# One copy of the cumulated sums to SBUF, and a later table of exp(A) stored from GpSimd's queue

## The diff under test

The sums are copied once from PSUM to an SBUF tile (`acum`, which takes the place of `m0`), and the first part, the subtraction and exp read that copy. `b_c(1)` waits for the copy instead of the subtraction. Exp is formed at the end of group 2 into the place of `w1`, and its 32 transfers are issued by GpSimd behind the 48 of the parts.

```diff
-        ecs = sb("pecs", [HEADS, NC, P], F32)
+        ecs, acum = w1[:, :].rearrange("p (c t) -> p c t", c=NC), m0
...
@@ sync
-                sp.wait_ge(s_ecs, 1)
-                for J in range(G):
-                    for r in range(2):
-                        for q in range(2):
-                            h = 16 * J + 8 * r + 4 * q
-                            sp.dma_start(ecs_dram[J, q, :, r, :, :].rearrange("c i t -> i c t"), ecs[h:h + UP, :, :])\
-                              .then_inc(s_ecst, 16)
...
@@ gpsimd, behind the stores of the parts
+                pool.wait_ge(s_ecs, 1)
+                for J in range(G):
+                    for r in range(2):
+                        for q in range(2):
+                            h = 16 * J + 8 * r + 4 * q
+                            pool.dma_start(ecs_dram[J, q, :, r, :, :].rearrange("c i t -> i c t"),
+                                           ecs[h:h + UP, :, :]).then_inc(s_ecst, 16)
...
@@ scalar, decays() in group 2
                     act.wait_ge(s_cum, 3)
-                    act.activation(ecs[:, :, :], banks(2, 2).rearrange("p (c t) -> p c t", c=NC), ACT.Exp)\
-                       .then_inc(s_ecs, 1)
-                    act.activation(part[0][:, :], banks(2, 2), ACT.Copy).then_inc(s_parta, 1)
+                    act.activation(acum[:, :], banks(2, 2), ACT.Copy).then_inc(s_acum, 1)
+                    act.wait_ge(s_acum, 1)
+                    act.activation(part[0][:, :], acum[:, :], ACT.Copy).then_inc(s_parta, 1)
...
@@ scalar, after group 2
                 act.activation(lnd_part[1][:, :], lnd_rest[:, :], ACT.Copy).then_inc(s_lnd, 1)
+                act.activation(ecs[:, :, :], acum[:, :].rearrange("p (c t) -> p c t", c=NC), ACT.Exp)\
+                   .then_inc(s_ecs, 1)
...
@@ vector, cumulate()
-                    dve.wait_ge(s_ecs, 1)
                     dve.wait_ge(s_parta, 1)
-                    dve.tensor_tensor(rest[:, :], banks(2, 2), part[0][:, :], ALU.subtract).then_inc(s_keep, 1)
+                    dve.tensor_tensor(rest[:, :], acum[:, :], part[0][:, :], ALU.subtract).then_inc(s_keep, 1)
...
@@ tensor, b_c(1)
-                        pe.wait_ge(s_keep, 1)
+                        pe.wait_ge(s_acum, 1)
```

## The program it belongs to

```python
dt = jax.nn.softplus(dt + dt_bias)
A_dt = (A[None, None, :] * dt).reshape(b, nchunk, CH, H).transpose(0, 3, 1, 2)
A_cs = jnp.cumsum(A_dt, axis=-1)
Lmat = jnp.exp(segsum(A_dt))            # from the three bf16 parts of A_cs
...
sdo = jnp.exp(A_cs).transpose(0, 2, 3, 1)   # the table of exp(A)
Y_off = jnp.einsum('bclhn,bchpn->bclhp', Cc, prev_states) * sdo[..., None]
```

## Where the time went without the edit

| what | value |
|---|---|
| median of 3 runs (lowest, highest) | 1984.64 us (1984.46, 1988.3) |
| profiled execution, its own time | 1986.51 us |
| profiled execution, span | 1984.7 us |
| PE busy | 1889.2 us, 95% |
| DVE / ACT / POOL busy | 70% / 55% / 26% |
| PE busy, tenths per 1/40 of the span, first six | 6 7 9 8 9 9 |
| PE busy in 75 to 90 us, 90 to 105 us, 150 to 165 us | 12.43, 12.08, 11.46 us of 15.00 |
| a table load of ScalarE (L545) | 1.28 us |

### Its profile

One profiled execution on the slowest core, in us unless ns is written; L12 is line 12 of the kernel. 1 busy time (PEld: TensorE's weight loads), 2 busy tenths in 40 slices (PEclk: granted clock), 3 DMA queues, 4 the chain that ended last, 5 costly groups with the idle time before them and its releaser, 6 DMA issues. The chain is left out here.

```text
span 1984.7 us, 30913 instructions
## 1 busy us (share of the span) xinstructions
PE 1889.2 (95%) x10834; PEld 1531.5 (77%) x10834; DVE 1394.6 (70%) x1646; ACT 1090.5 (55%) x1350; POOL 520.0 (26%) x373
## 2 busy tenths in 40 slices
PE   6798999999999999999999999999999999968997
PEld 5687877787778777877787778778877787757886
DVE  7766778677857785778577857785778577873236
ACT  4533676467646764676467646764676467632233
POOL 1340351035103510351035103510351035200001
PEclk9999999999999999999999999999999999989999
DMA  2365434343434343434343434343434343511122
GB/s 92 96 183 176 146 120 134 112 144 119 134 113 144 120 133 112 144 120 133 113 144 121 132 113 144 120 133 113 144 121 132 113 144 122 173 53 38 48 70 90
DMA packets 121770, 240.79 MB, mean 121 GB/s; under 512 B 18560, under 2 KB 45824, under 8 KB 121664
## 3 DMA queue, kind: packets, MB, share of 16 engines
q1 hardware_dynamic: 119280, 235.27, 38.3%
q0 software_dynamic: 2384, 3.94, 0.6%
HBM read 221.33 MB, written 17.83 MB: 120 GB/s over the span
## 5 line engine op out<-in xcount | busy, mean ns | idle before, releaser
L60 PE MATMUL psum<-xT_hi,w_hi 128*128 128x512 f32 x1336 | 543.9, 407 | 24.1 <-DVE w_lo L1059 11.0
L62 PE MATMUL psum<-xT_hi,w_lo 128*128 128x512 f32 x1336 | 523.8, 392 | 0.0
L61 PE MATMUL psum<-xT_lo,w_hi 128*128 128x512 f32 x1336 | 522.8, 391 | 0.0
L1361 POOL TENSOR_TENSOR hsc<-hb,cpar 128x1024 f32<-128x1024 f32 x64 | 137.3, 2146 | 887.0 <-ACT hb L1148 887.0
L1243 DVE SCALAR_TENSOR_TENSOR hb<-psum,cpar,hb 128x1023 f32<-128x1023 f32 x189 | 242.2, 1282 | 129.7 <-ACT hb L1129 125.2
L60 PEld LDWEIGHTS psum<-xT_hi,w_hi 128*128 128x128 f32 x1336 | 252.0, 189 | 97.9 <-issue 23.8
L62 PEld LDWEIGHTS psum<-xT_hi,w_lo 128*128 128x128 f32 x1336 | 251.9, 189 | 55.7
L61 PEld LDWEIGHTS psum<-xT_lo,w_hi 128*128 128x128 f32 x1336 | 252.4, 189 | 47.6
L1214 DVE TENSOR_TENSOR m_t<-m_t,bcg 128x1024 f32<-128x1024 f32 x128 | 185.4, 1448 | 94.3 <-ACT m_t L1087 92.8
L68 PE MATMUL psum<-w_hi,g_hi 128*128 128x512 f32 x512 | 206.1, 403 | 3.0 <-DVE g_lo L1296 2.6
L70 PE MATMUL psum<-w_hi,g_lo 128*128 128x512 f32 x512 | 203.0, 396 | 0.0
(11 more groups left out here) (151 smaller groups left out, 2942.3 us busy)
## 6 DMA issues: line engine op xcount, KB each, us to landing
bcg<-bcg_scratch SPq DMA_DIRECT2D x128, 768.0 KB, 4.9
w_raw<-w_main SPq DMA_DIRECT2D x256, 256.0 KB, 2.7
edec<-ecs_scratch SPq DMA_DIRECT2D x224, 128.0 KB, 4.6
w_raw<-w_ffn SPq DMA_DIRECT2D x22, 256.0 KB, 2.5
w_raw<-w_down SPq DMA_DIRECT2D x22, 256.0 KB, 2.6
w_raw<-w_bcdt SPq DMA_DIRECT2D x17, 256.0 KB, 2.9
bcg_scratch<-hb SPq DMA_DIRECT2D x8, 512.0 KB, 3.4
bcg_scratch<-pb_st SPq DMA_DIRECT2D x8, 512.0 KB, 3.6
```

The source lines that it names most:

```text
L60: pe.matmul(out, w_hi[:, w], x_hi[:, kc, cols], start=(kc == 0), stop=False)
L61: pe.matmul(out, w_hi[:, w], x_lo[:, kc, cols], start=False, stop=False)
L62: last = pe.matmul(out, w_lo[:, w], x_hi[:, kc, cols], start=False, stop=(kc == KC - 1))
L1361: pool.tensor_tensor(hsc[:, 4 * q + i, :], hb[i % 2][:, :], cpar[:, 4 * q + i, TAPS + 1:TAPS + 2].to_broadcast([P, L]), ALU.mult).then_inc ...
```

## A guess before measuring

The prologue was taken as one chain through TensorE's PSUM banks plus the load queue, the later heads as bound by TensorE. Gains 2.28 + 1.37 + 3.0 less 0.2 made 6.45 us, thus 1978.2 us, range 1975.5 to 1981.2.

## Timing with the edit

New time over old: 0.9978, so close to no change.

The changed kernel took 1983.33 us (median of 15 runs, 1980.81 to 1986.13). The kernel before, run beside it, took 1987.83 us (15 runs, 1984.46 to 1988.84); the 3 runs shown earlier are the first of these 15, and two of them are the lowest of all. The ratio is 0.9978, 95% interval 0.997 to 0.9986: faster by 4.4 us, with 2.8 to 6.0 us as the interval.

A forecast was written before the change was run, and what follows sets the result against it.

The forecast's parts named there:

- the price of 0.2 us for the late exp: Before the next group's weight split: extra ScalarE pass and two table switches cost only 0.2 us, TensorE already waiting there 2.4 us.
- One copy frees the banks 2.28 us earlier: Prologue, PSUM banks 2 and 3: one copy replaces three serial readers, so TensorE's next products start 2.28 us earlier.
- The shorter gap keeps the clock up, another 1.37 us: Products after the sums: if the shorter idle gap keeps TensorE's clock up, they take 2.05 instead of 3.42 us.
- The late weight load costs 3.0 us: SyncE's weight load behind 32 table stores: moving the stores to GpSimd removes TensorE's longest wait for split weights, 3.0 us.
- GpSimd has time for 32 more stores, at 0.49 us or twice that: GpSimd's queue after its 48 part stores: 32 more end near 140 or 155, before the prologue ends at about 181.

## Review

### Why the prediction was right in direction and wrong in size

The cause of the gain: two waits on TensorE's path went. The products that had waited 2.58 us until exp, the first part and the subtraction had read the sums from PSUM now wait 0.41 us for one copy, and the weight load that had stood behind 32 store issues (12.29 us) on SyncE's queue now comes in time, so that the last group lasts 2.0 us less. Each was run alone: the copy 4.5 us, with exp in its old place, the stores 3.7 us. The cause of the gain being only 4.4 us, 1987.83 to 1983.33: the late place of exp takes back 2.0 us by TensorE's waits, and some 3 us by the medians. With exp put back right behind the first part, and all else of the change kept, the kernel took 1980.4 us against 1988.49 us, 8.1 us faster; the change itself, run again, 5.1 us. The intervals of these two gains, 5.4 to 10.1 and 3.0 to 6.8 us, overlap; it is the waits that show the cause.

Two steps of the forecast failed: the price of 0.2 us for the late exp, and the base from which the time was counted. Point by point:

- "One copy frees the banks 2.28 us earlier": right. The wait shrank by 2.17 us in the first trace, by 2.24 us in the second.
- "The shorter gap keeps the clock up, another 1.37 us": the products did fall from 3.42 to 2.02 us, but the runs do not bear out the reason given, so this is luck in part. With the stores moved alone the gap was still 2.57 us, and the products took 2.02 us. In the change's first trace the low clock was met 8 us earlier, in the sums (granted clock 0.60 from 68 to 72 us, 1.00 before), which lost 0.64 us; in its second trace neither place had it. One trace cannot say that a low stretch belongs to the gap ahead of it.
- "The late weight load costs 3.0 us": mis-sized. That was the whole of TensorE's idle time there; when it went, a wait of 0.91 us for SiLU came up behind it. The last group shrank by 2.02 us in the traces, and the prologue's tail by another 0.6 us, which the sum did not have.
- "GpSimd has time for 32 more stores, at 0.49 us or twice that": right, 0.58 us each, done at 137.85, about 39 us ahead of need.
- "An extra pass and two table switches, I charge only 0.2 us, since TensorE waits there already, behind VectorE and a GpSimd operation": this step of the sum failed; it cost 2.0 us by the waits. The wait, ahead of the second weight tile of group 3, was taken for slack. ScalarE needs 1.28 us to load exp's table, 1.06 us for the pass and 1.28 us for the next load, and only then splits the weights. VectorE's part of the split starts 3.47 us later and, with GpSimd's operation over by then, takes 1.29 us instead of 3.21 us: so the wait grew by 1.55 us, from 2.38 to 3.93 us. And the switches were not two: the loop over groups 3 to 6 is entered with exp's table and left with SiLU's, and each pass has two loads. That brings waits of 0.62 us in groups 4 to 6, where the groups together last 0.46 us longer. A one-column SiLU behind exp removed the loads inside the loop but left a wait of 4.02 us at group 3 (1983.43 us); a one-column exp in place of the whole late pass left 3.06 us and the loads (1981.72 us).
- The base. The forecast of 1978.2 us was counted from 1984.64 us, the median of three runs. Fifteen runs gave 1987.83 us, so 3.2 us of the miss of 5.1 us is the base, and 2.0 us is the gain, 4.4 us where 6.45 had been summed. In all its 59 timed runs the kernel before took 1984.27 to 1984.92 us six times and 1986.86 to 1990.45 us in the others; two of the first three happened to be of the six. From 1984.64 us the measured gain would have ended at 1980.2 us, inside the stated range of 1975.5 to 1981.2; from 1987.83 us the forecast gain ends at 1981.4 us.

The Trainium skill, "ScalarE: Activation LUTs", section "Table sets: the hidden batching unit", says to batch calls by set and not by function. This case agrees: before, three exps stood behind one load at 70.74, and the late one left that batch. Its section "What ACT_TABLE_LOAD costs" gives 1.283 us for the load and 1.38 us for a drain at each switch. The load agrees, 1.28 us; a drain of that size is not to be seen, since the load begins 0.02 us after the pass ahead of it ends (91.25 to 91.27) and exp begins 0.01 us after the load (92.55 to 92.56).

What stays open: by the waits, copy and stores without the late exp are worth 2.2 + 2.6 = 4.9 us, and the times say 8.1 us. In the trace with exp put back the prologue is 7.73 us shorter than in the trace before, and the 2.83 us beyond the waits lie at two places where only the kernel before ran at the lower clock. The same trace gave 2.86 us back behind the prologue, with a granted clock of 0.69 against 0.80 where the feed-forward part begins. One trace of each kernel does not show whether such stretches go with a kernel or only with the execution, so how much of the 8.1 us, and of the 3 us between the medians, is clock and not waits is not shown.

### What to carry to other kernels

A ScalarE function moved out of a batch of its table brought a load before it and one after it here, and, as it stood ahead of a loop, two in every pass: read which table stands at the loop's entry and at its end, and keep them the same. A wait that is already there is not all slack for new work when the new work joins the chain that ends it; here ScalarE's split stood in it, and 1.55 of 3.47 us came through. Three runs are too few for a base when the times of a kernel fall into two clusters, here 1984.3 to 1984.9 and 1986.9 to 1990.5 us. Stores that need a long series of issues, 12.29 us here, belong on a queue with no urgent load behind them.

### What was not expected of the hardware

The granted clock after the same idle time differed from run to run: after 2.57 or 2.58 us of idleness the same 16 products took 2.02 us in one kernel and 3.42 us in another, and after 2.38 us of waiting for the second weight tile of group 3 the projections began at 0.50 us per matmul in the kernel with exp moved back and at 0.79 us in the kernel before. Nor does the length of the wait foretell the stretch behind it. The projections behind this wait, from their first matmul to the transposes that follow, took:

| kernel | wait, us | projections, us |
|---|---|---|
| exp moved back | 2.38 | 11.01 |
| before | 2.38 | 12.45 |
| stores alone | 2.38 | 12.63 |
| copy alone | 2.39 | 12.63 |
| one-column exp | 3.06 | 13.89 |
| the change, first trace | 3.93 | 12.49 |
| the change, second trace | 3.93 | 13.36 |
| one-column SiLU | 4.02 | 12.64 |

In the first row the granted clock was 1.00 throughout (92 to 108 us); in all others it fell for a time. The stretch from 96 to 100 us of the trace with exp moved back, and of the change's second trace (the third number from the end is the granted clock):

```profile
96.00:100.00 4.00, 4.00 (x19) 3.34 (x18) 3.72 (x4) 1.06 (x1) 4.00 (x9) 1.00 0.98 370
```

```profile
96.00:100.00 4.00, 3.23 (x8) 2.55 (x9) 3.62 (x4) 3.80 (x4) 4.00 (x9) 0.50 0.82 283
```
